# An expert's gathers moved ahead of the late rows' factors on POOL, with its row numbers made one step earlier

## The chip, the cores and the metric

The kernel runs on one core of a Trainium2 chip: TensorE (PE, with its weight loads as PEld), VectorE (DVE), ScalarE (ACT) and GpSimd (POOL) compute, SyncE (SP) issues most transfers, and POOL issues the gathers and scatters by row number. The metric is the device time of one execution in microseconds (us).

## What is computed

Two layers over 8192 tokens of 512 features, each with a layer norm before and after and a residual. The first is a state-space mixer; the change doesn't touch it. The second is a mixture of 16 experts in which each expert takes the 512 tokens that score highest for it:

```python
_, idx = jax.lax.top_k(logits.T, top_k)          # 16 experts x 512 tokens
xe = xn[idx]                                     # gather
h = jnp.einsum('ecd,efd->ecf', xe, fc1_weight) + fc1_bias[:, None, :]
h = jax.nn.gelu(h, approximate=False)
y = jnp.einsum('ecf,edf->ecd', h, fc2_weight) + fc2_bias[:, None, :]
contrib = (y * gates[:, :, None]).reshape(-1, d)
output = jnp.zeros((n_tokens, d)).at[flat_idx].add(contrib)   # gate_sums alike
output = jnp.where(assigned, output / gate_sums, output)
...
x = x + _layernorm(output)
```

A token can be taken by several experts or by none; its row is final when the last expert that takes it has added to it.

## The kernel before

The function `experts` holds the second layer: one instruction list for each engine, tied by semaphores, every order written out by hand. The loop goes over the experts e = 0 to 15 and, inside, over 16 **steps** f of 128 hidden features. In a step TensorE makes 12 matmuls of 128x512 for `up` (each operand is split in a head and a tail, three products, four blocks of 128 features) and 12 for `down` of the step before; so the order on TensorE is up(f), down(f-1). At step 1 it also makes the list of the next expert's tokens (`make_list`, L1455; `LIST_AT`) and folds it at step 3.

What the other engines do in a step, in their order:

- ACT: `hidden` (Gelu L1507, then its head L1509), `weight_heads` for two steps on (L1500, L1501), then what belongs to single steps: `token_heads` (L1514) for the next expert at steps 11 to 14, `norm_unit` (L1527), `norm_late` (L1519) at steps 6 and 7, `preset` (L1538) at 14 and 15.
- DVE: `turn_tokens` (L1623) at steps 11 to 14, `hidden_tail` (L1602), `weight_tails` two steps on (L1595, L1597), `turn_weights` three steps on (L1585, L1589), then by steps: the list's copies (1 and 3), `index` (L1613, L1616) at step `INDEXED`, `one_hot` (L1642 to L1652) at 6 to 9, `token_tails` (L1636) at 11 to 14, and after those `add_to_rows`, `stats_late` and `aggr_late` (L1686, L1706, L1712) at steps 0 to 4, `stats_unit` (L1720, L1724) at 9, 10 and 15. down(f) can't start before `hidden_tail(f)`.
- POOL, once an expert: `scale_unit` and `add_unit` of a third unit of the expert before, if it has one (experts 4, 7, 11 and 14 have); `write_rows` (L1863) of the expert before; `scale_late` (L1868 to L1874); `fetch` part 0, the 16 gathers of the next expert's tokens (L1855), which wait for `idx_ready`; `fetch` part 1, four gathers of gates (gp, L1839); `scale_unit`; `read_rows` (L1899); `add_late` (L1906), four additions of 128x512; `write_out` (L1913); a `scale_unit` (L1868 to L1874), `add_unit` (L1892, two additions), `read_x1` (L1919), `add_unit`.

Two kinds of rows are finished here. A **unit** is 256 neighbouring rows, final as they stand; a few are done in each expert. The **late rows** of expert e-1 are the 512 rows that it has just added to; they are normalised again and written by row number. For them DVE aggregates the statistics at step 4 of expert e (`aggr_late`, which raises `l_stats`), POOL makes scale and shift from them (`scale_late`, seven small dependent operations, raises `l_scaled`), ACT normalises with those (`norm_late`, four operations in two pairs, raises `l_normed`), and POOL then reads the next expert's rows into the buffer that this frees (`read_rows`) and adds and writes the late ones. The first late rows are expert 1's, so this work begins in expert 2. `index` turns the list into row numbers and raises `idx_ready`; it waits for the list and for the late rows written two experts before (L1609), whose numbers it overwrites.

DVE's `turn_tokens` at step 11 waits for all 16 gathers. SP loads the weights a quarter of an expert at a time and loads and stores the units.

Of the kernel before, what the change touches and what calls it, by code (L numbers as in the profile page):

```python
# [61 lines left out]
def need(eng, sem, value, alone=None):  # L62

    if not isinstance(value, int) or value > 0:
        if alone is not None and not isinstance(value, int):
            value = eng.to_reg(value)
            eng.wait_ge(alone, 1)  # L70
        eng.wait_ge(sem, value)
# [1217 lines left out]
def experts(nc, c, store, fc2_bias, of):  # L1289
    with ExitStack() as ctx:  # L1290
# [49 lines left out]
        acc_u, x1_u, out_u = (ap.rearrange("(u t p) d -> u p t d", t=UT, p=P) for ap in (c.acc.ap(), c.x1.ap(), of))  # L1340
        UNITS = N // (UT * P)
        xn_parts = c.xn.ap().rearrange("n (i d) -> (n i) d", i=DT)
        LIST_AT, INDEXED, GATHERED = 1, 5, 11
        HOT_AT = 6
        PAIRS = E // 2

        def first(e):
            return isinstance(e, int) and e == 0

        def final(e):  # L1350
            return isinstance(e, int) and e == E - 1
# [8 lines left out]
        def late(e):  # L1360
            return LATE <= e < E

        def unit_at(e, s):

            return units.index((e, s)) if (e, s) in units else None
# [128 lines left out]
        @block.scalar  # L1494
        def _(act):
            def weight_heads(e, f):
                n = FT * e + f
                act.wait_ge(w_turned, n + 1)
                need(act, h_done, n - 1)
                act.copy(w1[0][:, f % 4], w1t[:, f % 2]).then_inc(w1_head, 1)  # L1500
                act.copy(w2[0][:, f % 4], w2t[:, f % 2]).then_inc(w2_head, 1)  # L1501

            def hidden(e, f):
                n = FT * e + f
                need(act, h_done, n + 1, started)
                need(act, h_tail, n - 1, started)
                act.activation(h[:, f % 2], c.bank[4 + f % 2][:], ACT.Gelu, bias=c.b1[:, e, f:f + 1]).then_inc(h_ready, 1)  # L1507
                act.wait_ge(h_ready, n + 1)
                act.copy(hr[0][:, f % 2], h[:, f % 2]).then_inc(h_head, 1)  # L1509

            def token_heads(e, j, d):
                act.wait_ge(xe_turned, DT * e + d + 1)
                src = c.bank[d][:] if first(e) else xt[:, d % 2]
                act.activation(xet[0][:, j, d], src, ACT.Copy, scale=c.nw[:, d:d + 1]).then_inc(xe_head, 1)  # L1514

            def norm_late(e, tiles):
                act.wait_ge(l_scaled, e - LATE + 1)
                for t in tiles:
                    act.activation(yb[:, t], share[:, t, 0:D], ACT.Identity, bias=l_small[:, 4, t:t + 1],  # L1519
                                   scale=l_small[:, 3, t:t + 1]).then_inc(l_normed, 1)  # L1520

            def norm_unit(e, s):
                u = unit_at(e, s)
                if u is not None:
                    act.wait_ge(u_scaled, u + 1)
                    for t in range(UT):
                        act.activation(u_ac[:, s, t, 0:D], u_ac[:, s, t, 0:D], ACT.Identity,  # L1527
                                       bias=u_small[:, s, 4, t:t + 1], scale=u_small[:, s, 3, t:t + 1]).then_inc(u_normed, 1)

            def preset(e, j, tiles):  # L1530

                act.wait_ge(b2_in[j], 16 * (e // 2 + 1))
                act.wait_ge(gate_ready, e + 1)
                need(act, l_summed, CT * (e - LATE))
                if e == LATE:
                    act.wait_ge(share_ready, CT * LATE)
                for t in tiles:
                    act.activation(yb[:, t], b2[:, j], ACT.Copy, scale=gate[:, j, t:t + 1]).then_inc(l_preset, 1)  # L1538

            weight_heads(0, 0)  # L1540
            weight_heads(0, 1)
            for d in range(DT):
                token_heads(0, 0, d)

            def pair(i):
                for j in range(2):
                    e = 2 * i + j
                    for f in range(FT):
                        hidden(e, f)
                        if f < FT - 2:  # L1550
                            weight_heads(e, f + 2)
                        elif not final(e):
                            weight_heads(e + 1, f + 2 - FT)
                        if not final(e) and GATHERED <= f < GATHERED + DT:
                            token_heads(e + 1, 1 - j, f - GATHERED)
                        if f == 2:
                            norm_unit(e - 1, 2)
                        if late(e - 1):
                            if f == 6:
                                norm_late(e - 1, (0, 1))  # L1560
                            if f == 7:
                                norm_late(e - 1, (2, 3))
                        if f == 13:
                            norm_unit(e, 0)
                        if f == 15:
                            norm_unit(e, 1)
                        if late(e) and not final(e):
                            if f == 14:
                                preset(e, j, (0, 1))
                            if f == 15:  # L1570
                                preset(e, j, (2, 3))
            for i in range(PAIRS):
                pair(i)
            norm_late(E - 1, range(CT))
# [252 lines left out]
        def _(pool):  # L1827
# [4 lines left out]
            def rows_of(e, t):  # L1832
                return bass.IndirectOffsetOnAxis(ap=idx[:, e % 3, t:t + 1], axis=0)

            def fetch(e, j, part):
                if part == 1:
                    need(pool, gate_ready, e - 1, started)
                    for t in range(CT):
                        pool.indirect_dma_start(out=gp[:, j, t], out_offset=None, in_=c.probs.ap(), in_offset=rows_of(e, t),  # L1839
                                                bounds_check=N - 1).then_inc(gp_in, 16)  # L1840
                    return
                need(pool, idx_ready, e + 1, started)
                need(pool, xe_turned, DT * e, started)
                if first(e):
                    for t in range(CT):
                        pool.indirect_dma_start(out=xe_rows[:, t], out_offset=None, in_=c.xn.ap(), in_offset=rows_of(e, t),
                                                bounds_check=N - 1).then_inc(row_in[t], 16)
                else:
                    for n in range(NT):
                        fetch_one(e, j, n)  # L1850

            def fetch_one(e, j, n):
                if not first(e):
                    at = bass.IndirectOffsetOnAxis(ap=idx_part[:, j, n:n + 1], axis=0)
                    pool.indirect_dma_start(out=xe[:, n], out_offset=None, in_=xn_parts, in_offset=at,  # L1855
                                            bounds_check=DT * N - 1).then_inc(xe_in, 16)
# [30 lines left out]
            def add_unit(e, s):  # L1887
                u = unit_at(e, s)
                if u is not None:
                    for t in range(UT):  # L1890
                        pool.wait_ge(u_normed, UT * u + t + 1)
                        pool.tensor_tensor(u_x[:, s, t], u_x[:, s, t], u_ac[:, s, t, 0:D], ALU.add).then_inc(u_summed, 1)  # L1892
# [47 lines left out]
            for e in range(E):  # L1940
                j = e % 2
                scale_unit(e - 1, 2)
                if late(e - 1):
                    write_rows(e - 1)
                elif e > 0:
                    give(e - 1, 1 - j)
                add_unit(e - 1, 2)
                if late(e - 1):
                    scale_late(e - 1)
                if not final(e):  # L1950
                    fetch(e + 1, 1 - j, 0)
                    fetch(e + 1, 1 - j, 1)
                scale_unit(e, 0)
                if late(e):
                    read_rows(e)
                if late(e - 1):
                    add_late(e - 1)
                    write_out(e - 1)
                scale_unit(e, 1)
                add_unit(e, 0)  # L1960
                if late(e):
                    read_x1(e)
                add_unit(e, 1)
# [31 lines left out]
```

## Time and profile before

| | |
|---|---|
| median of three runs | 2504.32 us (2499.67 to 2505.85) |
| profiled execution | 2495.41 us, span 2493.6 |
| expert part | from about 1000 us of the span on |
| PE busy | 2265.3 us (91%) |
| DVE busy | 1845.3 us (74%) |
| POOL busy | 1389.9 us (56%) |
| ACT busy | 1080.9 us (43%) |

The page gives busy times over the whole span; the expert part has to be read from views of its own. In a timeline a row is: start in us of the span, duration, engine, line, operation, output<-inputs, shape and count, and in brackets the idle time of the engine before it with what ended it. Neighbouring rows of one kind are merged, with their number behind the x. A span of a POOL transfer row is the time in which POOL makes it; the data land later.

### The profile page before, as it was taken

To read this page: it belongs to the slowest core of one execution; us is meant where nothing else is said; L and a number is where in the kernel's file an instruction comes from. 1 tells how busy PE (TensorE), PEld (TensorE's weight loads), DVE (VectorE), ACT (ScalarE), POOL (GpSimd) and SP (SyncE) were. 2 spreads that over 40 slices of the span, in tenths; PEclk is the share of its full clock that TensorE was granted. 3 is DMA by queue.
4 is the path that set the end of the run, shared out by engine and by line. 5 is a ranking of instruction groups with operands and counts; after the bars stand their busy time and mean duration, and the time that the engine had idled before them with its cause. 6 is when DMAs were issued, how large, how long until landed. Compare 5 with 4: busy or idle time off the path is not lost.

```text
span 2493.6 us, 32640 instructions
## 1 busy us (share of the span) xinstructions
PE 2265.3 (91%) x10471; PEld 1794.2 (72%) x10471; DVE 1845.3 (74%) x3308; ACT 1080.9 (43%) x1789; POOL 1389.9 (56%) x1597
## 2 busy tenths in 40 slices
PE   7998999999999701999999999999999999999996
PEld 3477777777777501788887777877878887887875
DVE  6664565565656488668798798898898898898784
ACT  4653323332232200445455455555455455555552
POOL 5621546454454521327568568568667668667653
PEclk9998999999999855999999999999999999999998
DMA  8985344344431150579988979989988998998981
GB/s 284 312 283 204 122 145 139 126 140 141 155 129 69 69 78 26 95 129 171 193 183 176 212 177 183 202 181 190 208 184 171 199 197 183 200 200 172 222 178 62
DMA packets 400213, 417.01 MB, mean 167 GB/s; under 512 B 37520, under 2 KB 304800, under 8 KB 393920
## 3 DMA queue, kind: packets, MB, share of 16 engines
q1 hardware_dynamic: 367568, 332.61, 57.0%
q0 software_dynamic: 29504, 81.23, 12.1%
q10 hardware_dynamic: 2992, 1.32, 0.2%
q8 instruction: 76, 1.25, 0.2%
q14 instruction: 73, 0.60, 0.1%
HBM read 296.99 MB, written 118.08 MB: 166 GB/s over the span
## 4 chain that ended last, share of the span: by engine, by line
PE 22%; DVE 16%; POOL 9%; issue 9%; DMA 4%; ACT 1%; POOLq 0%; ACTq 0%; DVEq 0%; PEldq 0%
PE bank L1427 21%; POOL e_xe L1855 8%; DMA e_xe<-xn,e_idx_part 3%; DVE e_hr L1602 2%; DVE e_w L1597 2%; DVE e_xet L1636 2%; DVE e_w1t L1585 2%; DVE e_w2t L1589 2%; DVE e_w L1595 2%; DVE e_xt L1623 1%; DVE e_share L1686 0%; ACT e_h L1507 0%; DVE e_idx L1616 0%; ACT e_hr L1509 0%; PE bank L1455 0%
## 5 line engine op out<-in xcount | busy, mean ns | idle before, releaser
L1427 PE MATMUL bank<-e_w,e_hr 128*128 128x512 f32 x3072 | 752.9, 395 | 35.8 <-DVE e_hr L1602 34.9
L1427 PE MATMUL bank<-e_xet,e_w 128*128 128x512 f32 x3072 | 737.7, 390 | 3.7 <-DVE e_xet L1636 3.7
L1427 PEld LDWEIGHTS bank<-e_w,e_hr 128*128 128x128 f32 x3072 | 576.5, 189 | 170.3 <-DVE e_hr L1602 50.9
L1427 PEld LDWEIGHTS bank<-e_xet,e_w 128*128 128x128 f32 x3072 | 578.6, 188 | 124.7 <-issue 4.1
L1855 POOL DMA_INDIRECT e_xe<-xn,e_idx_part x240 | 314.5, 1310 | 175.0 <-issue 96.1
L1507 ACT ACTIVATE e_h<-bank,b 128x512 f32<-128x512 f32 x256 | 176.0, 687 | 520.0 <-PE bank L1427 519.3
L821 PE MATMUL bank<-m_xt,w_in 128*128 128x512 f32 x1536 | 374.0, 399 | 6.1 <-DVE m_xt L1004 6.1
L821 PEld LDWEIGHTS bank<-m_xt,w_in 128*128 128x128 f32 x1536 | 288.2, 189 | 74.3 <-DVE m_xt L1004 6.3
L1602 DVE TENSOR_TENSOR e_hr<-e_h,e_hr 128x512 fp32r<-128x512 f32 x256 | 196.9, 769 | 147.8 <-ACT e_hr L1509 147.8
L1500 ACT CAST e_w<-e_w1t 128x512 fp32r<-128x512 f32 x256 | 158.3, 618 | 168.2 <-DVE e_w2t L1589 168.2
L1597 DVE TENSOR_TENSOR e_w<-e_w2t,e_w 128x512 fp32r<-128x512 f32 x256 | 200.9, 785 | 0.0
L821 PE MATMUL bank<-w_out,m_yr 128*128 128x512 f32 x768 | 189.6, 403 | 2.3 <-DVE m_yr L1060 2.2
L1595 DVE TENSOR_TENSOR e_w<-e_w1t,e_w 128x512 fp32r<-128x512 f32 x256 | 184.9, 722 | 0.3
L1585 DVE STREAM_TRANSPOSE e_w1t<-e_w1n 128x512 uint32<-128x512 uint32 x256 | 179.4, 701 | 0.0
L821 PEld LDWEIGHTS bank<-w_out,m_yr 128*128 128x128 f32 x768 | 143.3, 190 | 43.8 <-DVE m_yr L1060 10.4
L1589 DVE STREAM_TRANSPOSE e_w2t<-e_w2n 128x512 uint32<-128x512 uint32 x256 | 170.4, 665 | 0.0
L1509 ACT CAST e_hr<-e_h 128x512 fp32r<-128x512 f32 x256 | 158.9, 621 | 8.1
L1501 ACT CAST e_w<-e_w2t 128x512 fp32r<-128x512 f32 x256 | 157.7, 616 | 0.0
L910 ACT ACTIVATE m_v<-m_v,m_small 128x512 f32<-128x512 f32 x64 | 47.0, 805 | 239.8 <-POOL m_small L960 239.8
L957 POOL TENSOR_SCALAR m_small<-m_mv 128x4 f32<-128x4 f32 x16 | 3.2, 198 | 264.6 <-DVE m_mv L1082 264.6
L1863 POOL DMA_INDIRECT acc<-e_share,e_idx x56 | 56.7, 1012 | 149.2 <-DVE e_share L1686 136.4
L1018 DVE BATCH_NORM_STATS2 m_six<-m_v 128x6 f32<-128x512 f32 x64 | 44.4, 694 | 96.9 <-POOL m_v L963 96.9
(263 smaller groups left out, 3003.6 us busy)
## 6 DMA issues: line engine op xcount, KB each, us to landing
e_w1n<-in_L_ffn_fc_weight_dram SPq DMA_DIRECT2D x256, 256.0 KB, 8.2
e_w2n<-in_L_ffn_fc_weight_dram SPq DMA_DIRECT2D x256, 256.0 KB, 8.7
raw<-decay SPq DMA_DIRECT2D x16, 1088.0 KB, 5.7
acc<-m_zero SPq DMA_DIRECT2D x16, 1056.0 KB, 5.3
e_u_ac<-acc SPq DMA_DIRECT2D x32, 528.0 KB, 8.3
xg<-in_L_attn_x_dram SPq DMA_DIRECT2D x16, 1024.0 KB, 7.4
x_turned<-at_in SPq DMA_DIRECT2D x16, 1024.0 KB, 5.0
at_in<-x_turned SPq DMA_DIRECT2D x16, 1024.0 KB, 5.3
```

The source lines that it names most:

```text
L821: ins = pe.matmul(bank, w, m, start=first_mm and n == 0, stop=last_mm and n == len(ops) - 1)
L1427: ins = pe.matmul(bank, w, m, start=first_mm and n == 0, stop=last_mm and n == len(ops) - 1)
L1500: act.copy(w1[0][:, f % 4], w1t[:, f % 2]).then_inc(w1_head, 1)
L1501: act.copy(w2[0][:, f % 4], w2t[:, f % 2]).then_inc(w2_head, 1)
L1507: act.activation(h[:, f % 2], c.bank[4 + f % 2][:], ACT.Gelu, bias=c.b1[:, e, f:f + 1]).then_inc(h_ready, 1)
L1509: act.copy(hr[0][:, f % 2], h[:, f % 2]).then_inc(h_head, 1)
L1585: dve.transpose(blocks_turned(w1t[:, f % 2]).bitcast(U32), w1n[:, q % 2].rearrange("p (i k) d -> p k i d", k=Q)[:, k].rearrange("p i (c a) ...
L1589: dve.transpose(w2t[:, f % 2].rearrange("p (n b) -> p n b", b=BLK).bitcast(U32), w2n[:, q % 2, :, k * BLK:(k + 1) * BLK].bitcast(U32)).the ...
L1595: dve.tensor_tensor(w1[1][:, f % 4], w1t[:, f % 2], f32(w1[0][:, f % 4]), ALU.subtract).then_inc(w1_tail, 1)
L1597: dve.tensor_tensor(w2[1][:, f % 4], w2t[:, f % 2], f32(w2[0][:, f % 4]), ALU.subtract).then_inc(w2_tail, 1)
L1602: dve.tensor_tensor(hr[1][:, f % 2], h[:, f % 2], f32(hr[0][:, f % 2]), ALU.subtract).then_inc(h_tail, 1)
L1855: pool.indirect_dma_start(out=xe[:, n], out_offset=None, in_=xn_parts, in_offset=at, bounds_check=DT * N - 1).then_inc(xe_in, 16)
```

## The change

`index` of the next expert moves from step 5 to step 4 (there it stands ahead of `aggr_late`). On POOL the 16 gathers move ahead of `scale_late`, which then stands between them and the four gathers of gates. `norm_late` on ACT moves from steps 6 and 7 to steps 9 and 10. Nothing is added or removed.

```diff
-        LIST_AT, INDEXED, GATHERED = 1, 5, 11
+        LIST_AT, INDEXED, GATHERED = 1, 4, 11
...
                         if late(e - 1):
-                            if f == 6:
+                            if f == 9:
                                 norm_late(e - 1, (0, 1))
-                            if f == 7:
+                            if f == 10:
                                 norm_late(e - 1, (2, 3))
...
                 add_unit(e - 1, 2)
+                if not final(e):
+                    fetch(e + 1, 1 - j, 0)
                 if late(e - 1):
                     scale_late(e - 1)
                 if not final(e):
-                    fetch(e + 1, 1 - j, 0)
                     fetch(e + 1, 1 - j, 1)
                 scale_unit(e, 0)
```

## Rows read from the trace of the kernel before

**Rows 1.** The page's chain that ended last, shares of the span by line:

```profile
PE bank L1427 21%; POOL e_xe L1855 8%; DMA e_xe<-xn,e_idx_part 3%; DVE e_hr L1602 2%; DVE e_w L1597 2%; DVE e_xet L1636 2%; DVE e_w1t L1585 2%; DVE e_w2t L1589 2%; DVE e_w L1595 2%; DVE e_xt L1623 1%; DVE e_share L1686 0%; ACT e_h L1507 0%; DVE e_idx L1616 0%; ACT e_hr L1509 0%; PE bank L1455 0%
```

**Rows 2.** Timeline of TensorE, the list matmuls in experts 1, 2 and 14:

```profile
1098.09 1.07 PE L1455 MATMUL bank<-e_hot_tok,e_hot_hi 128*128 128x128 bf16 x16
...
1186.59 1.07 PE L1455 MATMUL bank<-e_hot_tok,e_hot_hi 128*128 128x128 bf16 x16
...
2297.58 1.07 PE L1455 MATMUL bank<-e_hot_tok,e_hot_hi 128*128 128x128 bf16 x16
```

**Rows 3.** Timeline of all engines, expert 4, steps 10 and 11:

```profile
1422.57 0.69 DVE L1602 TENSOR_TENSOR e_hr<-e_h,e_hr 128x512 fp32r<-128x512 f32 x1 [0.43 <-ACT e_hr L1509]
...
1423.72 2.88 PE L1427 MATMUL bank<-e_xet,e_w 128*128 128x512 f32 x12
...
1426.44 2.88 PE L1427 MATMUL bank<-e_w,e_hr 128*128 128x512 f32 x12
...
1433.48 0.71 DVE L1623 STREAM_TRANSPOSE e_xt<-e_xe 128x512 uint32<-128x512 uint32 x1 [6.28 <-DMA e_xe<-xn,e_idx_part]
...
1434.82 4.61 PE L1427 MATMUL bank<-e_w,e_hr 128*128 128x512 f32 x12 [2.78 <-DVE e_hr L1602]
```

**Rows 4.** View of waits: who waits for whom, us in total, times, longest:

```profile
DVE e_xt L1623 <- DMA e_xe<-xn,e_idx_part: 69.7, 15, 6.3
...
ACT e_yb L1519 <- POOL e_l_small L1874: 10.6, 1, 10.6
```

**Rows 5.** Timeline, expert 4, ACT at steps 6, 9 and 10:

```profile
1401.73 1.52 ACT L1519 ACTIVATE e_yb<-e_share,e_l_small 128x512 f32<-128x512 f32 x2
...
1417.53 0.62 ACT L1501 CAST e_w<-e_w2t 128x512 fp32r<-128x512 f32 x1
...
1421.20 0.69 ACT L1507 ACTIVATE e_h<-bank,b 128x512 f32<-128x512 f32 x1 [3.05 <-PE bank L1427]
```

**Rows 6.** Timeline, expert 4, gates' first gather and the late rows' adds:

```profile
1427.08 1.01 POOL L1839 DMA_INDIRECT e_gp<-probs,e_idx  x1 [0.30 <-issue]
...
1441.36 6.07 DVE L1636 SCALAR_TENSOR_TENSOR e_xet<-e_xt,nw,e_xet 128x512 fp32r<-128x512 f32 x1
...
1441.84 5.04 POOL L1906 TENSOR_TENSOR e_x1r<-e_x1r,e_yb 128x512 f32<-128x512 f32 x4
```

**Rows 7.** Timeline, expert 4, aggregation, factors, index and first gather:

```profile
1393.09 0.33 DVE L1712 BATCH_NORM_AGGREGATE e_l_mv<-e_l_six 128x2 f32<-128x6 f32 x4
...
1396.21 0.51 POOL L1874 TENSOR_SCALAR e_l_small<-e_l_small 128x4 f32<-128x4 f32 x1
...
1399.08 0.68 DVE L1616 CAST e_idx<-e_tokens 32x4 uint32<-32x4 f32 x4
...
1400.62 1.17 POOL L1855 DMA_INDIRECT e_xe<-xn,e_idx_part  x1 [3.90 <-DVE e_idx L1616]
```

**Rows 8.** Timeline, expert 4, the 3rd, 12th and 16th gather:

```profile
1403.85 2.25 DVE L1642 TENSOR_TENSOR e_hot_hi<-pos_hi,iota_hi 128x2048 bf16<-128x2048 bf16 x1
1403.90 3.09 POOL L1855 DMA_INDIRECT e_xe<-xn,e_idx_part  x1 [0.30 <-issue]
...
1420.22 1.01 POOL L1855 DMA_INDIRECT e_xe<-xn,e_idx_part  x1 [0.30 <-issue]
...
1425.77 1.01 POOL L1855 DMA_INDIRECT e_xe<-xn,e_idx_part  x1 [0.30 <-issue]
```

**Rows 9.** Timeline, the kernel's end, first and last operation of its factors:

```profile
2475.22 0.25 POOL L1868 TENSOR_SCALAR e_l_small<-e_share 128x4 f32<-128x4 f32 x1 [23.28 <-DVE e_l_mv L1712]
...
2477.81 0.20 POOL L1874 TENSOR_SCALAR e_l_small<-e_l_small 128x4 f32<-128x4 f32 x1
```

**Rows 10.** Timeline, expert 5's aggregation and one_hot, expert 14's last gather:

```profile
1490.52 0.33 DVE L1712 BATCH_NORM_AGGREGATE e_l_mv<-e_l_six 128x2 f32<-128x6 f32 x4
...
1498.71 2.25 DVE L1642 TENSOR_TENSOR e_hot_hi<-pos_hi,iota_hi 128x2048 bf16<-128x2048 bf16 x1
...
2349.51 1.01 POOL L1855 DMA_INDIRECT e_xe<-xn,e_idx_part  x1 [0.30 <-issue]
```

## The prediction

> **What bounds the kernel now.** I read the chain that ended last on the page first: in the expert part it is made of TensorE's matmuls and, unusually, of the POOL gathers e_xe with the wait for their landing and a row of VectorE (DVE) work behind them [rows 1]. So I split the expert part by experts. The list matmul L1455 runs once an expert, at step 1, and marks the period: from expert 1's to expert 2's 88.50 us, and from expert 1's to expert 14's 13 periods in 1199.49 us, 92.27 each [rows 2]. Expert 1 has none of the late-row work (it begins with `late(e - 1)` in expert 2), so its 88.50 is taken as the floor; 13 x 88.50 = 1150.5. The 13 periods lose **49.0 us**, all that this part can give back.
>
> Where it is lost shows in expert 4. DVE stands 6.28 us at step 11 for the last gather to land, and TensorE then 2.78 us for DVE's hidden tail; the 12 matmuls after that take 4.61 us instead of 2.88 [rows 3]. Over the kernel DVE waits 69.7 us in 15 such places [rows 4]. TensorE loses less than DVE: a hidden tail (L1602) starts 1.37 us after its Gelu began (1421.20 to 1422.57), is done at 1423.26, and its matmuls are due at 1426.44, a cover of 3.2 us [rows 3, 5]. A second loss follows: POOL's four adds of `add_late` take 5.04 us, and one DVE operation with two SBUF inputs takes 6.07 (0.69 the one in [rows 3]) and ends 0.55 us behind them [rows 6]. How much that costs depends on which step DVE is in when the adds start.
>
> **The change, part by part, in expert 4's own times.**
>
> *Index at step 4.* DVE reaches that point at 1393.09, where the aggregation L1712 stands now. The index is two groups of four small operations, 0.68 us the second; about 1.35 for both. The first gather starts 0.86 us after them (1399.76 to 1400.62) [rows 7]. So the gathers can start at 1393.09 + 1.35 + 0.86 = 1395.3, **5.3 us earlier**. Step 5 loses the same 1.35 us, so DVE's sum is unchanged; the aggregation slips by it, and nobody but `scale_late` waits for that. The index's own wait, for late rows written two experts before, ended long since. POOL is free then: it now waits there, first for the aggregation, then 3.90 us for the index [rows 7].
>
> *The train of 16 gathers.* Its length depends on what it meets: the gather beside `one_hot`'s first operation (1403.85, 2.25 us) takes 3.09 us instead of 1.01 and ends at 1406.99 [rows 8]. That operation stays at step 6. From 1395.3, at 1.3 to 1.8 us each, six gathers end before 1404.2 and the seventh is caught; now it is the third. The train is four places ahead: its last gather takes the place of today's 12th, 1420.22 to 1421.23, not 1425.77 [rows 8]. Today the landing follows the last start by 7.7 us (1433.46 less 1425.77); even so it would land at 1427.9, and DVE arrives no sooner than 1427.2 [rows 3]. **The wait of 6.28 us for the gathers goes**, with TensorE's 3.2 us of cover to spare.
>
> *What is late next.* The seven operations of `scale_late`, now done at 1396.72, run behind the gathers: 1421.3 plus 2.8 us (the last expert's, 2475.22 to 2478.01, beside an idle DVE) to 3.3 us (this expert's, 1393.42 to 1396.72) [rows 7, 9], so the factors come at S = 1424.1 to 1424.6; I take 1424.3. ScalarE (ACT) now waits for them once, at the very end [rows 4]. At step 9 it is ready at 1418.15 (1417.53 + 0.62) and would **stand 6.2 us**. Queued behind `norm_late` there is the Gelu of step 10, which starts at S + 1.52 (two normalisations) + 0.05 = 1425.9 instead of 1421.20, 4.7 us late [rows 5]. Less the 3.2 us of cover that is a TensorE hole of about **1.5 us** (1.3 to 1.8 from the ends of S). The wait for gathers gives way to a wait for factors one step earlier.
>
> *DVE and the adds after it.* DVE is held to 1427.3 at step 10 and, with its 4.64 us from there (1422.57 to 1427.2), turns the tokens at 1431.9 instead of 1433.48. Its second token tail, 7.88 us later (1433.48 to 1441.36), is due at 1439.8 [rows 3, 6]. POOL starts `add_late` 14.76 us after the first gp gather (1427.08 to 1441.84); that gather would start at S + 0.3, so the adds at 1439.4 [rows 6]. They again meet DVE in step 12 and hold it to 1439.4 + 5.04 + 0.55 = 1445.0; a token turn and a hidden tail add 1.3, so the matmuls of step 13 start at 1446.3. Unstalled they were due three steps of 5.44 (twice 1423.72 to 1426.44) after 1426.44, at 1442.8 [rows 3]. In all 3.6 us lost, 2.6 to 4.6 if the adds catch another of step 12's operations (an estimate, the step's own length on either side); with an allowance of 0.4 us for the first steps, where POOL's earlier adds fall, **4.0 us an expert**.
>
> *Three experts are worse.* Where the expert before has a third unit (5, 8, 12), POOL's `add_unit` holds DVE early: in expert 5 the aggregation stands at 1490.52 and `one_hot` at 1498.71 [rows 10]. The gathers would start at 1490.52 + 2.2 = 1492.7, only four pass before 1498.7, and the last takes the 14th place, 2.6 us behind the 12th. S and all behind it come 2.6 us later: 6.6 us lost. Expert 14 makes no list for another, so nothing catches its train; it ends at 2350.52 now [rows 10], 5.3 us earlier then, and S comes some 3 us earlier in the expert than in expert 4, within the cover. I take 1.3 us off for it, an estimate: the 2.5 us that an expert loses behind its hole (4.0 less 1.5), halved.
>
> *Sum.* Nine experts 9 x 4.0 = 36.0, three 3 x 6.6 = 19.8, expert 1 nothing: 55.8 against 49.0, +6.8 us. Expert 14 gives 1.3 back, expert 0 some 0.3. The hole in [rows 3] was followed by matmuls 1.7 us too long (4.61 less 2.88); for the three long holes I add half of that each time, together about 2 us. **+7 us**. The profiled execution took 2495.4 us (span 2493.6), so it would be 2502; the median of the runs shown, 2504.3, is 9 above it, and the forecast stands on that: **2511 us**.
>
> Moves with one answer: gp gathers, `read_rows` and `write_out` stay behind the same things and start some 2.4 us earlier; no DMA of SP's queue waits for the moved work; the last expert fetches nothing, so there the factors are early and its normalisation at steps 9 and 10 ends far ahead of the rows' next use.
>
> **A rule against the trace.** The gather that starts 0.05 us after `one_hot`'s first operation takes 3.09 us; the last of expert 14, which has no such operation, takes 1.01 [rows 8, 10]. The Trainium skill, "SBUF — State Buffer", section "Who interferes with whom", says that a tensor_tensor of VectorE takes only the shared pair's read interface, and infers that it doesn't hold up the descriptors of a POOL DMA; by it the moved train would run at its own pace, as in rival 1. The trace disagrees here, and I go by the trace.
>
> **Rivals.**
> 1. *The train runs unheld.* At 1.31 us a gather (1.01 + 0.30 of expert 14's last [rows 10]) it ends at 1395.3 + 15 x 1.31 + 1.0 = 1416.0; S is 1419.1, ACT waits 1 us, the Gelu is on time, and the adds end in DVE's slack. About 5 of the 49 us remain: 2504 - 44 = 2460. For it: the gathers' places do depend on DVE. Against: the operation that catches one has not moved.
> 2. *The new wait is shorter by 1 to 2 us,* since DVE and ACT stand and POOL runs freer beside them. Each us of S is worth a us in 12 experts, so S 1 us earlier gives about 2499 and 2 us earlier 2487. It decides the sign: the change breaks even at S = 1423.7 in expert 4, 0.6 before my figure.
> 3. *Slower, by the clock.* If every hole ahead of step 10 is followed by slow matmuls, as the one of 2.78 us was, 12 x 1.7 = 20 us are added: 2530. It decides from holes of about 2 us; mine are 1.5.
> 4. *The index doesn't come earlier,* as its wait for late rows holds DVE at step 4: S would be 5 us later and the time 2565. No wait of DVE there is in the trace.
>
> **How the numbers follow.** A difference of 0.3%, 7.5 us, is about what a measurement of this kernel can tell from none. The forecast's own arithmetic (+7, with +-8 from the ends of S and of the adds) has 0.6, of which a little under half is within 0.3%; rival 2 has 0.2, a third of it within 0.3% and the rest faster; rival 1 0.1; rival 3 0.08; rival 4 0.02. So slower 0.43, same 0.33, faster 0.24. The range takes in rival 2 to its end and most of rival 3: 2488 to 2527.
>
> **What would show it.** Right: the first gather 0.9 us behind an index at step 4; no DVE wait for e_xe; ACT waiting for e_l_small some 6 us in 12 experts (70 to 85 us in all); TensorE holes ahead of step 10's matmuls, not step 11's; adds that still meet DVE at step 12. Wrong: a train that ends before 1419 in expert 4's terms, an ACT that doesn't wait at step 9, or adds that miss DVE's two-input operations.

## The result, and the profile after

The changed kernel takes **2478.64 us** (median of five runs, 2474.72 to 2482.93), the kernel before beside it 2499.67 (five runs, 2492.57 to 2505.85): a ratio of 0.9916 with the interval 0.9893 to 0.9938. The forecast was 2511 us, 0.3% slower, with 2488 as its lower end. It missed on the other side: the change makes the kernel 0.8% faster. The profiled execution took 2482.93 us (span 2481.1), 12.5 us less than the profiled one of before.

The page's chain by line, against [rows 1], and the group of the `down` matmuls (the columns behind the bar: busy us, mean ns of one, idle us ahead of it and what ended most of it):

```profile
PE bank L1427 18%; POOL e_xe L1855 8%; DVE e_w L1597 4%; DVE e_hr L1602 3%; DVE e_w1t L1585 3%; DVE e_w L1595 2%; DVE e_w2t L1589 2%; DVE e_xet L1636 2%; DVE e_share L1686 1%; DVE e_l_six L1706 1%; DVE e_xt L1623 1%; DVE e_u_six L1720 1%; ACT e_h L1507 1%; ACT e_hr L1509 1%; POOL e_l_small L1872 1%
...
L1427 PE MATMUL bank<-e_w,e_hr 128*128 128x512 f32 x3072 | 748.6, 394 | 27.8 <-DVE e_hr L1602 27.1
```

The landing of the gathers (DMA e_xe, 3% before) is out of the chain, and a factor operation of POOL (L1872) is in it. The waits of the kernel after (who waits for whom, us in total, times, longest), against [rows 4]:

```profile
DVE e_hr L1602 <- ACT e_hr L1509: 215.1, 127, 7.4
...
POOL e_xe L1855 <- DVE e_idx L1616: 101.1, 14, 33.9
...
ACT e_yb L1519 <- POOL e_l_small L1874: 87.6, 14, 10.6
...
PE bank L1427 <- DVE e_hr L1602: 27.1, 22, 3.7
...
DVE e_xt L1623 <- DMA e_xe<-xn,e_idx_part: 3.5, 2, 2.2
```

DVE's wait for the gathers fell from 69.7 to 3.5 us, both that are left in experts 0 and 1. ACT's wait for the factors rose from 10.6, once, to 87.6 in 14 places (the 10.6 of the kernel's end among them, so 77.0 are new). TensorE's for the hidden tails fell from 34.9 us (25 times) to 27.1. One wait replaced another, and the new one costs TensorE less.

The timeline of expert 4, against [rows 3, 5 to 8]. This expert begins 3.52 us earlier than in the trace of before (its first Gelu at 1364.27 against 1367.79); add that to compare:

```profile
1391.77 1.05 POOL L1855 DMA_INDIRECT e_xe<-xn,e_idx_part  x1 [5.14 <-DVE e_idx L1616]
...
1400.48 2.98 POOL L1855 DMA_INDIRECT e_xe<-xn,e_idx_part  x1 [0.30 <-issue]
...
1416.69 1.01 POOL L1855 DMA_INDIRECT e_xe<-xn,e_idx_part  x1 [0.30 <-issue]
...
1420.37 0.20 POOL L1874 TENSOR_SCALAR e_l_small<-e_l_small 128x4 f32<-128x4 f32 x1
1420.60 1.52 ACT L1519 ACTIVATE e_yb<-e_share,e_l_small 128x512 f32<-128x512 f32 x2 [5.99 <-POOL e_l_small L1874]
1421.08 1.16 POOL L1839 DMA_INDIRECT e_gp<-probs,e_idx  x1 [0.52 <-issue]
1422.03 0.67 ACT L1507 ACTIVATE e_h<-bank,b 128x512 f32<-128x512 f32 x1
...
1423.38 0.69 DVE L1602 TENSOR_TENSOR e_hr<-e_h,e_hr 128x512 fp32r<-128x512 f32 x1 [4.75 <-ACT e_hr L1509]
...
1424.13 3.02 PE L1427 MATMUL bank<-e_w,e_hr 128*128 128x512 f32 x12 [1.05 <-DVE e_hr L1602]
...
1434.94 5.03 POOL L1906 TENSOR_TENSOR e_x1r<-e_x1r,e_yb 128x512 f32<-128x512 f32 x4
...
1435.77 4.76 DVE L1636 SCALAR_TENSOR_TENSOR e_xet<-e_xt,nw,e_xet 128x512 fp32r<-128x512 f32 x1
...
1441.78 3.02 PE L1427 MATMUL bank<-e_w,e_hr 128*128 128x512 f32 x12 [1.03 <-DVE e_hr L1602]
```

Read it downward: the seventh gather is the one that meets `one_hot`, the train ends, the seven factor operations follow (0.20 us after 1420.37 they are done), ACT has stood 5.99 us for them, the Gelu of step 10 starts late, DVE and TensorE behind it, with a hole of 1.05 us ahead of step 10's matmuls; then POOL's four adds hold DVE (4.76 us for an operation of 0.7), and a second hole of 1.03 us follows. In experts' periods (first Gelu to first Gelu): expert 1 takes 88.41 us, the floor; experts 3, 4, 7, 10, 11 and 12 take 91.45 to 91.47; experts 2, 6 and 13, whose trains end 1.7 to 2.2 us earlier in the expert, 89.95 to 90.35; experts 8 and 9, whose trains end 1.4 and 1.0 us later, 92.79 and 92.69; expert 5 takes 96.96.

### The profile page after: what moved, and what is told of

Its sections match the earlier page's. It is cut to its first block, busy times and chain, and to the rows that moved or that the text cites. A ratio compares the mean times of both kernels' runs of the same rounds, so it can differ in the third digit from the quotient of the medians.

```text
span 2481.1 us, 32640 instructions
## 1 busy us (share of the span) xinstructions
PE 2260.8 (91%) x10471; PEld 1792.3 (72%) x10471; DVE 1841.9 (74%) x3308; ACT 1078.7 (43%) x1789; POOL 1383.2 (56%) x1597
## 4 chain that ended last, share of the span: by engine, by line
DVE 21%; PE 19%; POOL 9%; issue 9%; ACT 2%; POOLq 0%; DMA 0%; ACTq 0%; DVEq 0%; PEldq 0%
PE bank L1427 18%; POOL e_xe L1855 8%; DVE e_w L1597 4%; DVE e_hr L1602 3%; DVE e_w1t L1585 3%; DVE e_w L1595 2%; DVE e_w2t L1589 2%; DVE e_xet L1636 2%; DVE e_share L1686 1%; DVE e_l_six L1706 1%; DVE e_xt L1623 1%; DVE e_u_six L1720 1%; ACT e_h L1507 1%; ACT e_hr L1509 1%; POOL e_l_small L1872 1%
## 5 line engine op out<-in xcount | busy, mean ns | idle before, releaser
L1427 PE MATMUL bank<-e_w,e_hr 128*128 128x512 f32 x3072 | 748.6, 394 | 27.8 <-DVE e_hr L1602 27.1
L1855 POOL DMA_INDIRECT e_xe<-xn,e_idx_part x240 | 309.0, 1288 | 192.1 <-DVE e_idx L1616 101.1
L1602 DVE TENSOR_TENSOR e_hr<-e_h,e_hr 128x512 fp32r<-128x512 f32 x256 | 185.6, 725 | 215.5 <-ACT e_hr L1509 215.1
L1597 DVE TENSOR_TENSOR e_w<-e_w2t,e_w 128x512 fp32r<-128x512 f32 x256 | 216.4, 845 | 0.0
L1595 DVE TENSOR_TENSOR e_w<-e_w1t,e_w 128x512 fp32r<-128x512 f32 x256 | 179.7, 702 | 0.3
```

The source lines that it names most:

```text
L1427: ins = pe.matmul(bank, w, m, start=first_mm and n == 0, stop=last_mm and n == len(ops) - 1)
L1595: dve.tensor_tensor(w1[1][:, f % 4], w1t[:, f % 2], f32(w1[0][:, f % 4]), ALU.subtract).then_inc(w1_tail, 1)
L1597: dve.tensor_tensor(w2[1][:, f % 4], w2t[:, f % 2], f32(w2[0][:, f % 4]), ALU.subtract).then_inc(w2_tail, 1)
L1602: dve.tensor_tensor(hr[1][:, f % 2], h[:, f % 2], f32(hr[0][:, f % 2]), ALU.subtract).then_inc(h_tail, 1)
```

## Experiments

Ratios are to the kernel before, run on the same chip (its medians 2498.6 to 2499.8 us).

**1. The index alone.** The kernel before with one number changed:

```diff
-        LIST_AT, INDEXED, GATHERED = 1, 5, 11
+        LIST_AT, INDEXED, GATHERED = 1, 4, 11
```

> The kernel before with the index at step 4 alone; POOL still makes the factors ahead of the gathers, ACT normalises at steps 6 and 7. Theory A (gather wait, factor wait and the lock by POOL's adds are three separate losses): the gathers wait for the factors, which slip by the index's 1.35 us, and start about 2.4 us earlier than before; the train is two places ahead of one_hot and ends at the 14th place; DVE's wait for e_xe falls from 69.7 us to 20 to 45, ACT waits for no factors, TensorE's holes at step 11 nearly vanish. Time 2465 to 2480. Rival B (the gain of the change comes from POOL's order, the index step alone is too little to matter): 2495 to 2500.

Measured: 2500.7 us, ratio 1.0006 (0.9989 to 1.0024). Its timeline of POOL and DVE in expert 4, and its wait for the gathers:

```profile
1390.97 0.25 POOL L1868 TENSOR_SCALAR e_l_small<-e_share 128x4 f32<-128x4 f32 x1 [4.81 <-DVE e_l_mv L1712]
...
1395.38 1.17 POOL L1855 DMA_INDIRECT e_xe<-xn,e_idx_part  x1 [0.64 <-issue]
...
1420.46 1.01 POOL L1855 DMA_INDIRECT e_xe<-xn,e_idx_part  x1 [0.30 <-issue]
...
1427.98 0.71 DVE L1623 STREAM_TRANSPOSE e_xt<-e_xe 128x512 uint32<-128x512 uint32 x1 [4.77 <-DMA e_xe<-xn,e_idx_part]
```
```profile
DVE e_xt L1623 <- DMA e_xe<-xn,e_idx_part: 64.1, 15, 6.3
```

POOL waits for the aggregation (L1712), which slipped behind the index, and makes the factors first; in the experts with late rows the gathers start only 0.4 to 1.4 us earlier in the expert than before (in expert 8 0.7 later), and DVE waits 64.1 us for them instead of 69.7. Experts 0 and 1 have no factors to make: there the gathers start 5.4 us earlier, and of the 5.6 us by which DVE's wait fell 4.4 are theirs. So theory A missed, and the early row numbers are worth nothing while the factors stand ahead of the gathers.

**2. The order alone.** The changed kernel with `INDEXED` back at 5: the gathers ahead of the factors, the index where it was.

```diff
-        LIST_AT, INDEXED, GATHERED = 1, 4, 11
+        LIST_AT, INDEXED, GATHERED = 1, 5, 11
```

> The changed kernel with the index back at step 5: POOL's order and the later normalisation without the earlier row numbers. Theory A (each us by which the factors come later is a us in 12 experts): gathers start and end where they did in the kernel before, factors 5.3 us later than in the changed one, ACT stands some 11 us at step 9, holes of 6 to 7 us ahead of step 10: 2530 to 2560. Rival B: the wait is hidden by DVE's own wait for the gathers, 2495 to 2505.

Measured: 2567.06 us, ratio 1.0278 (1.0258 to 1.0298). The direction was foreseen, the size not. The factors come some 3.8 us later in the expert than in the changed kernel. Its timeline of an expert (4), and the granted clock behind the hole (window view; the last columns are granted clock, DMA share, GB/s):

```profile
1439.78 1.52 ACT L1519 ACTIVATE e_yb<-e_share,e_l_small 128x512 f32<-128x512 f32 x2 [9.93 <-POOL e_l_small L1874]
...
1443.30 5.43 PE L1427 MATMUL bank<-e_w,e_hr 128*128 128x512 f32 x12 [4.99 <-DVE e_hr L1602]
```
```profile
1441.70:1448.50 6.80, 5.20 (x12) 4.13 (x13) 5.91 (x13) 6.16 (x11) 5.50 (x10) 0.50 0.36 119
```

Behind a hole of 4.99 us the granted clock is 0.50, the lower level, and 12 matmuls take 5.43 us; such a stretch of 6.8 us stands in ten experts (in experts 10 and 11 it is 3.4 us long behind the same hole). So the two halves of the change, the index and the order (with the later normalisation, which was not tried by itself), belong together: alone, one does nothing and the other loses 2.8%.

**3. The factors later by a known amount.** The changed kernel, and the same with three or six repeats of the factors' first operation (the same values again):

```diff
                 need(pool, l_normed, CT * (e - LATE))
+                for _ in range(3 if e < E - 1 else 0):
+                    own.then(pool.tensor_scalar(l_small[:, 0], share[:, :, D], 1e-16, 1.0, ALU.max, ALU.mult))
```

> The changed kernel with scale_late's first small operation made three times more in every expert but the last call (the same values again). A repeat takes about 0.33 us (1417.78 to 1418.11 in the changed kernel's trace), so the factors come some 1.0 us later; all else is the changed kernel, the result too. Theory A: what the forecast missed is the place of the factors and of the adds behind them, and each us of it is a us in 12 or 13 experts: 2479 + 12 = 2491, between 2488 and 2495; the Gelu of step 10 and the matmuls behind it 1.0 us later in the expert. Theory B: the place of the adds in DVE's step decides, not their time, so that a shift of 1 us either costs under 4 us in all (2477 to 2482) or catches another operation and costs a step, 2500 and above.

> The same with six repeats, the factors some 2.0 us later. Theory A: 2479 + 24 = 2503, between 2498 and 2510, about the time of the kernel before: the whole gain of the change gone with 2 us of POOL in an expert. Longer holes ahead of step 10 (3.0 us instead of 1.05) may add half clock on top; then up to 2530. Theory B: under 2490, or beyond 2515 without half clock.

> The changed kernel once more, on the chip of the two kernels above, as their base: 2475 to 2484 us if its time doesn't depend on the chip; both theories say the same of it.

Measured: the changed kernel 2481.88 us, ratio 0.9934 (0.9918 to 0.9949); with three repeats 2494.45, 0.9983 (0.9973 to 0.9992); with six 2514.53, 1.0066 (1.0048 to 1.0084). The first us costs 12.6 us, the second 20.1: theory A held for the first, and the second lies above its 2510, inside what it left for half clock. Between 1 and 2 us of POOL's time in an expert decide the sign of the change. Expert 4 with three repeats:

```profile
1420.11 1.52 ACT L1519 ACTIVATE e_yb<-e_share,e_l_small 128x512 f32<-128x512 f32 x2 [6.91 <-POOL e_l_small L1874]
...
1423.64 4.62 PE L1427 MATMUL bank<-e_w,e_hr 128*128 128x512 f32 x12 [1.98 <-DVE e_hr L1602]
```

ACT's wait is 0.92 us longer than in the changed kernel, the hole 0.93; now, behind 1.98 us, the matmuls are slow (4.62 us instead of 3.02), which [rows 3] showed behind 2.78 us. But behind the same hole in experts 6, 7, 10 and 11 they are not; expert 7 of this run:

```profile
1701.45 3.01 PE L1427 MATMUL bank<-e_w,e_hr 128*128 128x512 f32 x12 [1.99 <-DVE e_hr L1602]
```

The length of a hole alone does not tell, then, whether the clock falls. Of the 1.6 us the expert pays little: its period is 92.70 us, and experts 6, 7, 10 and 11, with no half clock, take 92.4, because the step with POOL's adds, three steps later, takes 6.4 us in place of 7.9 and gives 1.5 of it back. With six repeats experts 3, 4, 6, 7 and 11 take 93.3 to 93.6, another 0.6 to 1.2 us each; what goes beyond the line are experts 8 and 9 with 98 us, where the half clock lasts 6.8 us.

**4. The normalisation one step later.** The changed kernel with `norm_late` at steps 10 and 11:

```diff
-                            if f == 9:
-                                norm_late(e - 1, (0, 1))
                             if f == 10:
+                                norm_late(e - 1, (0, 1))
+                            if f == 11:
                                 norm_late(e - 1, (2, 3))
```

> The changed kernel with norm_late one step later, at steps 10 and 11. Theory A: the factors come within 1 us of ACT's arrival at step 10, so the Gelu of step 10 is on time; DVE is about 4 us further ahead and meets POOL's adds in step 13, where TensorE has cover. ACT's wait for e_l_small falls from 87.6 us to 20 to 30 (10.6 of it at the end), the holes ahead of step 10 vanish and an expert with late rows takes 88.8 to 90 us: 2450 to 2462. Rival B (ACT's wait costs nothing since DVE has slack, what remains are the adds): 2474 to 2483 as the changed kernel.

Measured: 2469.66 us, ratio 0.9874 (0.9856 to 0.9893); better than the change, and short of the expectation by 8 us. Its waits:

```profile
DVE e_xt L1623 <- DMA e_xe<-xn,e_idx_part: 27.5, 14, 3.4
ACT e_yb L1519 <- POOL e_l_small L1874: 27.2, 10, 10.5
PE bank L1427 <- DVE e_hr L1602: 21.6, 24, 2.2
```

The holes ahead of step 10 are gone. But DVE now reaches `turn_tokens` on time and waits for the landing again. Its timeline in expert 3:

```profile
1326.09 1.01 POOL L1855 DMA_INDIRECT e_xe<-xn,e_idx_part  x1 [0.30 <-issue]
...
1335.66 0.71 DVE L1623 STREAM_TRANSPOSE e_xt<-e_xe 128x512 uint32<-128x512 uint32 x1 [2.59 <-DMA e_xe<-xn,e_idx_part]
```

DVE can start 9.6 us after the start of the last gather; in the same expert of the kernel before it was 7.2. In the changed kernel the factor wait hides that. And the adds, now relative to an earlier DVE, hold it in step 13 of most experts, so that the step from 14 to 15 takes 6.1 to 9.6 us instead of 5.44.

**5. The adds taken away.** The changed kernel with 8 of 512 columns added in `add_late`; the rest of those rows is not added.

```diff
-                    pool.tensor_tensor(x1r[:, t], x1r[:, t], yb[:, t], ALU.add).then_inc(l_summed, 1)
+                    pool.tensor_tensor(x1r[:, t, 0:8], x1r[:, t, 0:8], yb[:, t, 0:8], ALU.add).then_inc(l_summed, 1)
```

> The changed kernel in which POOL's add_late adds 8 of the 512 columns only (the other columns of the late rows of experts 1 to 14 go without their sum): what POOL's four adds cost by holding DVE. Theory A: the operation of DVE that took 4.8 us takes 0.7, the hole of about 1 us ahead of step 13 vanishes, the one ahead of step 10 stays; 1.0 to 1.5 us in each of 13 experts: 2458 to 2468. Rival B (the adds are the only loss left): 2440 to 2450; rival C (the adds fall in slack): 2475 to 2480.

Measured: 2459.05 us, ratio 0.9837 (0.9819 to 0.9854). Its waits:

```profile
ACT e_yb L1519 <- POOL e_l_small L1874: 79.4, 14, 10.6
PE bank L1427 <- DVE e_hr L1602: 8.8, 7, 2.4
```

ACT still stands 79.4 us for the factors, but TensorE hardly notices: expert 4 takes 88.97 us. The Gelu of step 10 is then 3.2 us late, just what the cover takes. The trains are somewhat earlier too (in expert 4 the last gather starts at 50.5 us of the expert instead of 52.4), so this run takes away the adds' hold and, with it, 1.3 us of the factors' lateness, and its gain is not that of the adds alone.

**6. The adds in other places.** One run puts each add directly ahead of its own scatter on POOL (`add_one` is the wait and the one addition), another makes them on DVE at the ends of steps 10 to 13 (`add_late` with the same waits):

```diff
                 for t in range(CT):
+                    if not final(e):
+                        add_one(e, t)
                     pool.wait_ge(l_summed, CT * (e - LATE) + t + 1)
...
                 if late(e - 1):
-                    add_late(e - 1)
                     write_out(e - 1)
```

> The changed kernel with POOL's four adds of late rows each directly ahead of the scatter of its rows, instead of all four ahead of all four. Theory A (an operation of DVE with two SBUF inputs is held for as long as POOL's adds follow one another): the longest one falls from 4.8 us to 1.8 or less, DVE runs on during the scatters (1.3 us each) and the hole ahead of step 13 vanishes, the one ahead of step 10 stays; the time comes near that of the kernel with shortened adds, 2459: 2459 to 2468. Rival B (each add holds DVE anew, the sum of the holds is the same 5 us): 2472 to 2482.

```diff
+                            for t in range(CT):
+                                if f == (10, 11, 12, 13)[t]:
+                                    add_late(e - 1, t)
...
                 if late(e - 1):
-                    add_late(e - 1)
                     write_out(e - 1)
```

> The changed kernel with the four adds of late rows on DVE, one each at the end of steps 10 to 13 (0.68 us each), and none on POOL. Theory A: DVE has 1.2 us to spare in each of these steps and no hold; the hole ahead of step 13 vanishes, ACT still waits some 5 us for the factors at step 9 with a hole of up to 1 us: 2457 to 2466. Rival B (DVE is the bound of these steps and each add of 0.68 us is paid in full, 2.7 us an expert): 2480 to 2500.

Measured: 2483.55 us, ratio 0.9940 (0.9921 to 0.9958), and 2485.36, 0.9949 (0.9936 to 0.9963). Neither gains on the change, where the forecasts by theory A had 2459 to 2468 and 2457 to 2466. In the first, all the token tails (duration in ns, shortest, median, longest):

```profile
L1636 DVE SCALAR_TENSOR_TENSOR e_xet<-e_xt,nw,e_xet x60: 700/712/1650, 1071.5 to 2371.2; 128x512 fp32r<-128x512 f32 x60
```

No operation takes 4.76 us any more, but each add holds one anew, for 0.3 to 1.6 us (in expert 4 two token tails and two weight tails, 3.9 us together, against 4.1 in the one hold), as rival B had it, and the long step comes later: the one from 14 to 15 takes 6.5 to 8.7 us where it is long. In the second, timeline of expert 4, the end:

```profile
1446.40 3.00 POOL L1900 TENSOR_TENSOR e_u_x<-e_u_x,e_u_ac 128x512 f32<-128x512 f32 x2
1446.48 1.77 DVE L1602 TENSOR_TENSOR e_hr<-e_h,e_hr 128x512 fp32r<-128x512 f32 x1 [0.49 <-ACT e_hr L1509]
1448.18 1.77 DVE L1595 TENSOR_TENSOR e_w<-e_w1t,e_w 128x512 fp32r<-128x512 f32 x1
```

POOL, freed of the late adds, makes a unit's adds (`add_unit`) earlier, and those hold two DVE operations (1.77 us each instead of 0.68); the last step takes 9.0 us instead of 8.16 in most experts. The hold moved.

**7. Both.** The adds on DVE (steps 11, 12, 13, 13) together with the normalisation at steps 10 and 11; the edits are those of 4 and 6.

> Both remedies: late rows added by DVE (steps 11, 12, 13, 13) and norm_late at steps 10 and 11. Theory A: neither the wait for factors nor the hold by POOL's adds reaches TensorE, an expert takes 88.4 to 89.2 us: 2443 to 2455, below every kernel so far. Rival B (with both gone the landing of the gathers, for which DVE waited 27 us in e2, takes their place): 2460 to 2470.

Measured: 2461.43 us, ratio 0.9852 (0.9829 to 0.9876), 6 above theory A's range and inside rival B's, and the fastest here that leaves nothing out. Its waits:

```profile
ACT e_yb L1519 <- POOL e_l_small L1882: 18.4, 5, 10.6
...
PE bank L1427 <- DVE e_hr L1602: 11.2, 18, 2.0
```

Against the change (2478.64 us) experiment 4 gained 9.0 us, the adds on DVE alone lost 6.7, and the two together gain 17.2: each uncovers what the other takes away. Against the change as it ran beside experiment 3 (2481.88) these are 12.2, 3.5 and 20.5, so that the loss of the adds on DVE is small beside what two sets of runs of one kernel differ by; and three of the four adds stand a step later here than in experiment 6. DVE does wait for the landing (19.1 us in 12 places), as rival B had it, but the steps that are longer than expert 1's are others: what is left is mainly POOL's `add_unit` at an expert's end (the last step takes 8.74 to 8.79 us instead of 8.16 in nine experts) and step 1 to 2 behind it (up to 7.8 instead of 6.45).

**8. A small `one_hot`.** The changed kernel, whose `one_hot` makes 2 of 64 tiles in all but the first two lists; later experts take expert 1's rows.

```diff
+                n = TILES if first(e) or (isinstance(e, int) and e == 1) else 2
...
-                    dve.tensor_tensor(hot_hi[:], c.pos_hi[:, e].unsqueeze(2).to_broadcast([P, TILES, HI]),
+                    dve.tensor_tensor(hot_hi[:, 0:n], c.pos_hi[:, of, 0:n].unsqueeze(2).to_broadcast([P, n, HI]),
...
```

> The changed kernel in which one_hot builds only 2 of 64 tiles from expert 2 on, always those of expert 1, so that all later experts take the rows of expert 1 (the output is not the reference's): the train of gathers without the operations that hold it. Theory A (a gather beside one_hot's wide operations is held, and each us of the factors is a us in 12 experts as long as TensorE has a hole): the train of 16 starts falls from 24.9 us to about 20.5, ACT's wait for e_l_small from 87.6 us to 20 to 45, the hole ahead of step 10 vanishes, the hole ahead of step 13 shrinks or vanishes: 2450 to 2462. Rival B (the gathers' length is set by their own descriptors, one_hot only lies beside them): trains of 24 to 25 us and 2475 to 2483.

Measured: 2459.55 us, ratio 0.9843 (0.9815 to 0.9871). All the gathers' durations (ns: shortest, median, longest), of the changed kernel and then of this one:

```profile
L1855 POOL DMA_INDIRECT e_xe<-xn,e_idx_part x240: 1006/1050/3087, 1033.0 to 2334.0; - x120
```
```profile
L1857 POOL DMA_INDIRECT e_xe<-xn,e_idx_part x240: 1005/1013/1557, 1035.8 to 2310.7; - x120
```

With the wide operations gone, none is longer than 1.56 us. Expert 4's train, first start to last, takes 20.3 us instead of 24.9, and ACT stands 2.39 us instead of 5.99. The holes ahead of step 10 are gone; what remains are the adds. The edit also spares DVE some 4 us in each expert, at steps 6 to 9, where the changed kernel had no hole.

## Why the prediction was wrong

*What held.* The index at step 4 let the gathers start at 1391.77 + 3.52 = 1395.29 in the old times (forecast 1395.3, before 1400.62), and the seventh was caught. The DVE wait for the gathers went; ACT waited 77.0 us without the end's 10.6 (70 to 85 forecast), and TensorE's holes stand ahead of step 10. Experiments 1 and 2 show that neither half of the change could do it alone.

*What failed* is the size of one term: **the 4.0 us that an expert loses.** In expert 4, in the old times (+3.52), it went so:

| | forecast | measured |
|---|---|---|
| factors done, S | 1424.3 | 1424.09 |
| Gelu of step 10 starts | 1425.9 | 1425.55 |
| hole ahead of step 10 | 1.5 | 1.05 |
| adds start | 1439.4 | 1438.46 |
| matmuls of step 13 start | 1446.3 | 1445.30 |
| loss of the expert | 4.0 | 3.04 |

Every step came in the order forecast and each a little earlier. S was 0.2 us early. The adds were 0.94 early: I had carried the 14.76 us from the first gates' gather to the adds over from [rows 6], and it shrank to 13.86, because the unit's factors between them took 2.90 us instead of 3.31 and the four row reads 5.51 instead of 6.10 (the gates' gathers took 0.2 more); that POOL runs freer while DVE stands is likely, and not tested by itself. So the matmuls behind the adds were 1.0 us earlier. (The forecast's own figures make 3.5, not 3.6 us lost, 1446.3 less 1442.8; the allowance of 0.4 for the first steps was right, 0.35 at step 2.) In the experts with shorter trains the loss was 1.54 to 1.94. The nine experts of the sum lost 2.73 on average instead of 4.0, 11.4 us less; the three with a third unit lost 16.0 together instead of 19.8, though not alike: 8.6 in expert 5, 4.4 in expert 8, and 3.1 in expert 12, no more than an ordinary one. Expert 9, reckoned as ordinary, lost 4.3. What the lower clock cost (experts 5 and 9) is inside these losses, so the allowance of 2 us on top falls away. In all 40.6 us over experts 1 to 13 against a forecast 55.8 and the 49.0 of before. On the profiled executions the whole is -12.5 us where I had +7; the 19.5 us between are the 15.2 of these losses, the clock's 2, a floor of 88.41 instead of 88.50 in 13 periods (1.2), and small ends.

*The fate of the rivals.* Rival 2 had the right direction, a POOL that is earlier than reckoned, but the wrong place: S came 0.2 us early, not 1 to 2, and by the prediction's own break-even, S = 1423.7, that alone would still be slower. What was early is POOL's path behind S, up to the adds. Its price, a us in 12 experts for each us, is what experiment 3 measured (12.6 us for the first). Rival 3 stayed away: the holes of 1.05 us were all followed by matmuls at the full clock (3.02 us). Longer ones went both ways: 3.67 us in expert 5 and 2.35 in expert 9 were followed by slow matmuls (5.49 and 4.32 us), 2.36 in expert 8 was not (3.01), and in experiment 3 holes of 1.98 to 2.00 us were in four experts and were not in four others. So its point, holes of about 2 us, does not decide it: the length of the hole alone does not tell. Its price was too high, as the adds' hole absorbs most of it. Rival 1 did not happen, but its premise was tested: experiment 8 lets the train run nearly unheld, and the time is 2459.55 us, where the rival had 2460. That they agree so closely is partly luck: experts 1 to 13 still lose 14.3 us there, held by POOL's adds, where the rival had left about 5, and its base was 9 us above the profiled execution. On this point the Trainium skill, "SBUF — State Buffer", "Who interferes with whom", which infers that a tensor_tensor doesn't hold up the descriptors of a POOL DMA, is not borne out here: with the wide `one_hot` the longest gather takes 3.09 us and without it 1.56.

*The other part of the miss* is the base. I set the forecast 9 us above the profiled execution, as the median of three runs stood. Over five runs the profiled execution of before lies 4.3 us below its median, and that of the change 4.3 above its own. 2511 less 2478.6 is 32.4 us: 19.5 from the terms, the other 12.9 from this. So of the 21.0 us between the two medians the traces account for 12.5; the rest is in no trace.

*What the range should have said.* The prediction itself put the break-even 0.6 us from its own S, with ends of S 0.5 apart and a place of the adds known to about 1 us. An error common to 12 experts is multiplied by 12; +-8 us for the sum was too narrow, and faster deserved as much chance as slower.

*One kernel, two times.* The third-unit expert 5 took 96.96 us in the first profiled execution of the changed kernel and 91.49 in that of experiment 3. The traces show where they part, first and then again:

```profile
1477.51 3.77 DVE L1602 TENSOR_TENSOR e_hr<-e_h,e_hr 128x512 fp32r<-128x512 f32 x1
1478.17 2.55 POOL L1892 TENSOR_TENSOR e_u_x<-e_u_x,e_u_ac 128x512 f32<-128x512 f32 x2
...
1517.91 5.49 PE L1427 MATMUL bank<-e_w,e_hr 128*128 128x512 f32 x12 [3.67 <-DVE e_hr L1602]
```
```profile
1476.98 3.60 POOL L1892 TENSOR_TENSOR e_u_x<-e_u_x,e_u_ac 128x512 f32<-128x512 f32 x2
1479.31 1.66 DVE L1613 TENSOR_SCALAR e_idx_part<-e_tokens 32x16 uint32<-32x16 f32 x4
...
1513.87 3.01 PE L1427 MATMUL bank<-e_w,e_hr 128*128 128x512 f32 x12 [1.05 <-DVE e_hr L1602]
```

In the first, POOL's adds for the third unit catch the hidden tail ahead of the index (3.77 us instead of 0.66); in the second they catch a copy of the index itself (1.66 us for four instead of 0.66). So the gathers start 30.1 us into the expert in the one and 28.5 in the other, the factors come 2.3 us later, and the hole is 3.67 us instead of 1.05, with the lower clock behind it. Expert 12 parts the same way the other way round, 91.47 and 92.80 us. What sets POOL's adds so that they catch the one or the other stays open.

## What to carry to other kernels

When a queue's work is reordered, the wait does not vanish: here DVE's 69.7 us for gathers became 77.0 us of ACT for factors, and what counts is how much of it reaches TensorE (in expert 4 a wait of 6.28 us made a hole of 2.78, one of 5.99 us in the new place a hole of 1.05). Where one engine's path recurs in every loop turn, reckon its lateness against that cover to a few tenths of a us, take durations between two of its steps from a row with the same neighbours, and if the break-even lies within that error, give both signs equal weight. Two holds in a row hide each other: against the same runs of the change, taking one away alone gave 9 us or lost a little, both together gave 17.

## What the hardware showed unexpectedly

- Splitting POOL's four adds of 5.03 us does not free DVE: the one operation of 4.76 us becomes four held for 0.3 to 1.6 us each, 3.9 us together in expert 4, and the run gains nothing.
- The time from the last gather's start to its landing, read where DVE waits for it, is not constant: 3.9 to 8.5 us in the kernel before, 7.5 to 9.8 in experiment 4. In expert 3 the last gather starts 4.9 us earlier in the expert there than before, and DVE's wait ends only 2.5 us earlier (9.6 us behind it instead of 7.2). Why is not tested.
- Holes of the same length end differently. In experiment 3, 12 matmuls behind 1.98 us took 4.62 us at half clock in expert 4, and behind 1.99 us 3.01 us at the full clock in expert 7; behind the hole of 4.99 us in experiment 2 the lower clock stayed for 6.8 us in most experts and for 3.4 in two. None of the holes of 1.05 us was followed by it (3.02).
